# Two halves of each inverse level in one stretch of TensorE, through diagonal and off-diagonal 32x32 blocks, and the norms' rows from two row groups

## What was changed

The first level keeps its two halves. In each of the other four, one step multiplies both halves: for each chunk index the four heads' blocks of half 0 on the diagonal, then those of half 1 one column group further on. Half 1 thus stands on partitions turned by one head after each such level, and after four it is back in its place. The step waits for both halves' matrices. The inverse norms of k and of q stand on different 32-row groups, and their rows are multiplied alternately from the two groups. All engines' step lists are reordered, `scan_s(3, 7)` moves close to the end of the VectorE list, and there are 106 `keep_warm` products, where there were 56.

```diff
-        headsel = sb("headsel", [32, 2 * A, 128])
+        headsel = sb("headsel", [64, 2 * A, 128])
-        rnT = sb("rnT", [2 * A * H, 128])
+        rnT = sb("rnT", [64, 128])
+        rn = sb("rn", [128, 2, 32])
...
-                V.tensor_copy(rs[:, 3, :], rs[:, 1, :]).then_inc(on(k, "rn_ready"), 1)
+                V.tensor_copy(rn[:, :, 0:A * H], rs[:, 1, :].rearrange("p (i n) -> p i n", i=2)).then_inc(on(k, "rn_ready"), 1)
...
-                for i in range(2):
-                    for a in range(A):
-                        t = mm(bank(bank1(k, i))[:, 128 * a:128 * a + 128], headsel[:, A * i + a, :], rnT[:, :])
+                for a in range(A):
+                    for i in range(2):
+                        q = slice(32 * i, 32 * i + 32)
+                        t = T.matmul(bank(bank1(k, i))[:, 128 * a:128 * a + 128], headsel[q, A * i + a, :], rnT[q, :],
+                                     start=True, stop=True, tile_position=(32 * i, 0))
...
-            def level(k, i):
-
-                l, f = i // 2, i % 2
-                eng.wait_ge(on(k, "e_ready"), 10 * nth(k) + i + 1)
-                w = slice(0 if l else 1, 2 if l < LEVELS - 1 else 1)
+            def first_level(k, f):
+
+                eng.wait_ge(on(k, "e_ready"), 10 * nth(k) + f + 1)
                 for g in range(8):
-                    t = mm4(bank(bank1(k, f))[:, 64 * g + 32 * w.start:64 * g + 32 * w.stop], E_[k == 1][:, 8 * f + g, :],
-                            XV[k == 1][:, 8 * f + g, w, :].rearrange("p w i -> p (w i)"))
+                    t = mm4(bank(bank1(k, f))[:, 64 * g + 32:64 * g + 64], E_[k == 1][:, 8 * f + g, :], XV[k == 1][:, 8 * f + g, 1, :])
                 t.then_inc(on(k, "m_ps"), 1)
+
+            def level(k, l):
+
+                eng.wait_ge(on(k, "e_ready"), 10 * nth(k) + 2 * l + 2)
+                n = 2 if l < LEVELS - 1 else 1
+                for g in range(8):
+                    for f in range(2):
+                        for h in range(H):
+                            q, o = slice(32 * h, 32 * h + 32), 32 * ((h + f) % H)
+                            t = T.matmul(bank(bank1(k, f))[o:o + 32, 64 * g:64 * g + 32 * n], E_[k == 1][q, 8 * f + g, :],
+                                         XV[k == 1][q, 8 * f + g, 0:n, :].rearrange("p w i -> p (w i)"), start=True, stop=True, tile_position=(32 * h, o))
+                        if g == 7:
+                            t.then_inc(on(k, "m_ps"), 1)
...
+            keep_warm(7, 4)
             scan_state(1, 0)
-            grams(2, 0)
             scan_solve(1, 0)
             scan_update(1, 0)
-            logits(0)
+            keep_warm(7, 3)
             scan_state(1, 1)
+            keep_warm(7, 5)
+            scan_solve(1, 1)
+            grams(2, 0)
             grams(2, 1)
-            level(2, 0)
-            scan_solve(1, 1)
             scan_update(1, 1)
-            level(2, 1)
-            level(2, 2)
+            keep_warm(7, 4)
+            first_level(2, 0)
+            keep_warm(7, 1)
             scan_state(1, 2)
+            first_level(2, 1)
+            keep_warm(7, 4)
...
```

## What the kernel has to compute

```python
q, k = l2norm(q), l2norm(k); v = v * beta; kb = k * beta    # per head
A = einsum('bhnid,bhnjd->bhnij', kbc, kc)                   # per chunk, 32 x 32
M = eye + tril(A, -1)
u, w = split(triangular_solve(M, concat([vc, kbc])))        # lower, unit diagonal
# scan over the chunks, from S = 0:
attn = tril(q_i @ k_i.T)
u_adj = u_i - w_i @ S
out_i = q_i @ S + attn @ u_adj
S = S + k_i.T @ u_adj
# then: streams of FIRs, v and out mixed by gates, norm, w_o, residual;
# 16 experts of 64 hidden units (top 2) and a shared expert, norm, residual
```

## Baseline

| | before |
|---|---|
| time, median of 3 | 438.12 us (432.44 to 453.87) |
| profiled execution: time, span | 430.76 us, 429.2 us |
| TensorE products busy | 368.8 us (86%), 7005 passes |
| VectorE busy | 262.4 us (61%) |
| ScalarE busy | 174.5 us (41%) |
| mean granted TensorE clock | 0.944 of full speed |
| chain that ended last | TensorE 59%, VectorE 26%, ScalarE 8%, issue 5% |
| of it the 128-row products (L1424) | 44% |
| of it the 32x32 products (L1436) | 12% |

### One profiled run, no edit

One profiled execution on the slowest core, in us unless ns is written; L12 is line 12 of the kernel. 1 busy time (PEld: TensorE's weight loads), 2 busy tenths in 40 slices (PEclk: granted clock), 3 DMA queues, 4 the chain that ended last, 5 costly groups with the idle time before them and its releaser, 6 DMA issues.

```text
span 429.2 us, 15598 instructions
## 1 busy us (share of the span) xinstructions
PE 368.8 (86%) x7005; PEld 254.3 (59%) x7005; DVE 262.4 (61%) x840; ACT 174.5 (41%) x358; POOL 7.3 (2%) x13
## 2 busy tenths in 40 slices
PE   0799995987899757699999999998999998885992
PEld 0366695754587656596546677775666456553552
DVE  3625656572254797653298996539887626877643
ACT  1352262133045624366754234673334673126211
POOL 1000001000001000001000000001000000000000
PEclk9999997999899959799899999999999988999998
DMA  8986007001005100000025000000000000000000
GB/s 240 258 163 112 3 4 125 3 5 29 3 5 99 28 3 5 4 3 2 2 57 92 2 3 5 28 3 2 2 2 6 7 19 0 0 2 24 0 2 24
DMA packets 22105, 14.75 MB, mean 34 GB/s; under 512 B 6748, under 2 KB 20168, under 8 KB 21912
## 3 DMA queue, kind: packets, MB, share of 16 engines
q1 hardware_dynamic: 20968, 12.52, 13.4%
q10 hardware_dynamic: 1072, 1.25, 0.9%
HBM read 11.62 MB, written 2.15 MB: 32 GB/s over the span
## 4 chain that ended last, share of the span: by engine, by line
PE 59%; DVE 26%; ACT 8%; issue 5%; DMA 1%; ACTq 0%; DVEq 0%
PE PS L1424 44%; PE PS L1436 12%; DVE SM L1043 4%; PE PS L1442 2%; DVE rs L851 2%; DVE rs L849 2%; DVE rs L850 2%; DVE x_all L878 2%; DVE ffn L1128 2%; DVE ffn L1114 1%; DVE stat L1014 1%; DVE SM L1046 1%; DMA x_all<-L_attn_hidden_states 1%; DVE st L856 1%; ACT L576 1%
## 5 line engine op out<-in xcount | busy, mean ns | idle before, releaser
L1424 PE MATMUL PS<-x2T,w 128*128 128x512 f32 x128 | 68.4, 638 | 4.9 <-DVE ffn L1114 2.3
L1424 PE MATMUL PS<-xnT,wtap 128*128 128x512 f32 x96 | 48.5, 647 | 1.2 <-ACT xnT L454 1.2
L601 ACT ACTIVATE ffn<-PS 128x512 f32<-128x512 f32 x36 | 21.3, 592 | 55.1 <-PE PS L1424 47.0
L1424 PEld LDWEIGHTS PS<-w,ffn 128*128 128x128 f32 x256 | 32.4, 197 | 9.4 <-issue 4.8
L1436 PE MATMUL PS<-XV,sq 32*32 32x64 f32 (+1 forms) x1920 | 32.3, 224 | 6.7 <-issue 6.2
L1424 PE MATMUL PS<-toep,v 128*128 128x128 f32 (+2 forms) x288 | 37.5, 279 | 0.1
L1424 PE MATMUL PS<-w,ffn 128*128 128x128 f32 x256 | 35.3, 287 | 2.5 <-DVE ffn L1128 2.5
L1424 PEld LDWEIGHTS PS<-toep,v 128*128 128x128 f32 (+1 forms) x288 | 35.0, 191 | 3.6 <-issue 1.9
L1436 PEld LDWEIGHTS PS<-XV,sq 32*32 32x32 f32 x1920 | 28.7, 118 | 10.2 <-issue 8.6
L1424 PEld LDWEIGHTS PS<-x2T,w 128*128 128x128 f32 x128 | 21.2, 196 | 21.7 <-issue 11.4
L1128 DVE TENSOR_TENSOR ffn<-ffn,PS 128x512 f32<-128x512 f32 x36 | 24.5, 683 | 13.6 <-PE PS L1424 10.8
(11 more groups left out here) (191 smaller groups left out, 624.9 us busy)
## 6 DMA issues: line engine op xcount, KB each, us to landing
v<-v_phases SPq DMA_DIRECT2D x16, 288.0 KB, 5.6
x_all<-L_attn_hidden_states ACTq DMA_DIRECT2D x8, 128.0 KB, 7.6
toep<-fir_matrix SPq DMA_DIRECT2D x1, 1024.0 KB, 9.3
w<-L_ffn_W SPq DMA_DIRECT2D x4, 256.0 KB
v_phases<-vP SPq DMA_DIRECT2D x4, 256.0 KB, 3.2
out<-x_all SPq DMA_DIRECT2D x8, 128.0 KB, 2.0
toep<-fir_matrix SPq DMA_DIRECT2D x1, 512.0 KB, 10.0
w<-L_ffn_W SPq DMA_DIRECT2D x1, 512.0 KB
```

The lines of the kernel that those rows point to most:

```text
L601: eng.activation(sg[:, n % 2, :], gate_bank(k, j), ACT.Silu).then_inc(s["sg_ready"], 1)
L1424: return T.matmul(o, lhsT, rhs, start=start, stop=stop)
```

## On the chip

The edit cost 4.5% of the run time.

| | before | after |
|---|---|---|
| time, median of 4 | 445.0 us (432.44 to 453.87) | 457.88 us (450.19 to 460.91) |
| ratio, by each kernel's undisturbed executions | 1 | 1.0449, 95% interval 1.0315 to 1.0584 |
| profiled execution: time, span | 430.76 us, 429.2 us | 460.91 us, 459.1 us |

Executions of one kernel differ by some per cent with the TensorE clock that they were granted: the ratio is taken over the undisturbed ones alone, while the profiled one of after is the slowest of its four, so its 30 us over the profile before overstate the change. What follows is held against other runs of the same lists.

What follows compares the result with a forecast made beforehand. The prediction took TensorE to bound the kernel from about 12 us on. Gains of 4 + 3 + 4 less 4, 7 us, plus 3 us from the reordering, gave 428 us, range 415 to 441 us.

Steps and rivals of the forecast that it cites:

- shorter levels: Levels of 64 columns: two blocks of a row group overlap, 7.8 us less at most, 4 us counted.
- shorter norms' rows: Norms' rows, 16 passes in 2.05 us, should halve on two row groups: 1 us a tile, 3 us counted.
- a higher clock with more dummy products: Second tile's scan, 30 dummies for six: 39.66 us busy would be about 32 at full clock; half counted, 4 us.
- the reordering: All step lists: an estimated 3 us off, since some 7 to 10 us of each stretch is idle on TensorE.
- a charge for the single wait and the dummies: Levels lose the halves' overlap; 50 more dummies take 14 us, most of it in waits: 4 us charged for both.
- The strongest way to the other side: No block overlap, vector work exposed, half the dummies exposed: 18 us more, 456 us; slower by over 2% had chance 0.13.

## Looking back

### Why the prediction was wrong

It forecast 428 us from four gains: shorter levels, shorter norms' rows, a higher clock with more dummy products, and the reordering, less a charge for the single wait and the dummies. The kernel took 457.88 us, 4.5% more than before by the ratio.

**The main cause is the new order of the steps.** With the new lists, dummies and norms' rows, but with each level in two halves with two waits through diagonal blocks, the kernel took 458.03 us (457.15 to 459.98), where the kernel before took 439.73 (431.98 to 450.44) beside it. With the norms' rows alone changed it took 437.70. The step that failed is the term of 3 us gained from the reordering, estimated because TensorE is idle in these stretches: the new lists cost about 18 us by those medians, and 25 us between the quickest executions of each. Idle time in a stretch shows that something is waited for; it doesn't show that other lists wait less. One part stays open: in the new lists the two halves of each level but the first stand one behind the other in every run, also in this one, so how much of the loss would go if other steps stood between them is not shown.

Where the order loses is seen in the traces. From the first scan's start to the second's the kernel before takes 58.4 us and the new lists 69.7 without the new blocks. The scan itself is no longer: from its first state product to the filter behind its last step it takes 38.7 us before and 37.9 after. What lies between that filter and the second scan grew. Only the last level of the second tile stood there, now its last three do. Busy time of that piece in the kernel before, in the kernel after, and in the old lists with one diagonal step for both halves (TensorE first, the clock third from the end):

```profile
119.70:139.40 19.70, 19.67 (x253) 15.96 (x253) 10.51 (x27) 10.13 (x16) 1.12 (x1) 1.00 0.30 55
122.60:152.60 30.00, 28.61 (x521) 24.05 (x517) 13.98 (x37) 14.22 (x21) 1.27 (x1) 0.78 0.27 46
120.00:144.90 24.90, 24.89 (x258) 20.74 (x261) 10.75 (x27) 10.02 (x16) 1.26 (x1) 0.73 0.21 39
```

The wide products that stood between the scan's steps are used up early, and the last steps then follow one another bare. TensorE's products in the kernel after, in that scan's last but one step, and the filter behind the scan; then that filter in the kernel before:

```profile
117.55 0.44 PE L1444 MATMUL PS<-S,kq 32*32 32x32 f32 x16
118.33 0.44 PE L1444 MATMUL PS<-r,XT 32*32 32x32 f32 x16 [0.34 <-DVE r L1000]
119.11 0.44 PE L1444 MATMUL PS<-u,kB 32*32 32x32 f32 x16 [0.34 <-ACT u L540]
...
122.64 4.26 PE L1432 MATMUL PS<-toep,v 128*128 128x128 f32 x18
```

```profile
119.73 2.33 PE L1424 MATMUL PS<-toep,v 128*128 128x128 f32 x18
```

Each step waits twice for a third of a microsecond, a group of 16 passes takes 0.44 us instead of 0.33, and behind the scan 18 passes of a filter take 4.26 us instead of 2.33. That is the half clock: behind the scan it is 0.78, and 1.00 in the kernel before, where a half of a level stands between the scan's last steps. The order is not alone in this. In the old lists with one step for both halves the filter takes 4.26 us too, and nearly the same passes take 24.9 us at 0.73. So of the 10 us that this piece grew by, about 5 can come from putting the halves together and the rest from the levels and other products left for behind the scan; no run parts the two in the new lists.

The last scan takes 47.7 us instead of 37.5. No level stands in it, and it took 46.9 to 48.3 us in every run with the new lists up to it, through turned or diagonal blocks, with one wait or two, and 37.0 to 38.7 in every run with the old lists. These 10 us are the order's alone. The third tile's gate logits now come inside it, behind them ScalarE's table loads and VectorE's weights and first mix, and VectorE's list has the scan's state behind all that. VectorE's timeline in the kernel after:

```profile
319.75 0.22 DVE L1000 TENSOR_TENSOR r<-vB,PS 128x64 f32<-128x64 f32 x1 [0.45 <-PE PS L1444]
323.25 0.28 DVE L1037 SCALAR_TENSOR_TENSOR z<-z,zl 128x112 f32<-128x112 f32 x1 [3.28 <-ACT zl L580]
...
324.81 3.89 DVE L1051 TENSOR_TENSOR SM<-SM,wt 128x3584 f32<-128x3584 f32 x1
...
329.34 0.21 DVE L1006 TENSOR_TENSOR S<-S,PS 128x64 f32<-128x64 f32 x1
```

The state waits from 320 to 329 us behind 3.28 us of idle time and the 3.89 us mix. TensorE's wait for that state, over the last scan, in the kernel after:

```profile
PE PS L1444 <- DVE S L1006: 4.6, 3, 3.3
```

It was 0.4 us before the change. In the kernel before, the same 3.89 us product ran from 290.32, ahead of that scan, while TensorE had the last tile's filters to do. Putting the old lists back only from the last scan on didn't mend it (460.44 us, and 47.0 us for that scan, of which TensorE waited 10.0 behind the same mix), since the filters that had covered the chain were already done. That this cover is the reason is argued from the traces; no run put the filters back.

**The levels.** The mechanism was right and its worth was not. The prediction counted 4 us of 7.8 because one row group might not feed two blocks at once. It does: a level of 64 columns went from 1.99 to 1.47 us, which over twelve levels would be 6.2 us at full clock. The Trainium skill's page "TensorEngine Tiling (Array Packing)", section "Key Properties", says that different tiles can load weights and multiply in parallel, and the shorter level agrees, for two blocks of one row group. But with the turned blocks the granted clock was lower. In a kernel of levels alone they ran at a mean clock of 0.56 to 0.58 where the diagonal ones had 0.93 to 1.00; that kernel doesn't price it, since TensorE stood idle between its levels at either clock. In the old lists with one step for both halves, the four executions with turned blocks had 0.866 to 0.882 and took 458.26 us, the four with diagonal blocks 0.895 to 0.926 and 449.97 us; in the new lists it was 457.88 us against 452.75. The times of these pairs point the same way, but each is within its intervals.

**The single wait.** The prediction charged 4 us for it and the dummies, and this term was too small as well. In the old lists the step for both halves through diagonal blocks lost 3.5% (449.97 us against 435.16 beside it, ratio 1.0351, 1.0231 to 1.047), some 15 us by the medians: between the second scan and the third the scan waited 7 us longer for VectorE, and behind the first scan the clock fell. In the new lists undoing the single wait brought nothing back: 458.03 us. So its cost and the order's don't add up.

**The norms' rows.** 2.05 became 1.16 us, as forecast, but of the 3 us on the path none showed: 437.70 us against 439.73, with ranges that lie over one another.

**The clock and the dummies.** The forecast was that 30 dummies lift the clock of the second tile's scan and give 4 us. They do lift it where they stand: without them it was 0.66 and 0.50 from 160 to 170 us, where the kernel after has 1.00. The step from the clock to the time failed: without those dummies the kernel took 458.53 us, the same. From the second scan to the third the clock was 0.74 with turned blocks and 0.90 with diagonal ones and two waits, 0.83 in the kernel before; even at 0.90 the stretch took 64.5 us, where it had taken 60.4. So these dummies were not the cost that the prediction feared either. With 33 more the kernel took 452.21 us, and the interval of its ratio (1.0179 to 1.0566) doesn't tell it from the kernel after's 1.0449. Of the 50 new dummies 26 stand ahead of the first scan and behind the last and were not taken out alone; with diagonal blocks these stretches were 0.7 and 2.1 us shorter than before the change.

The strongest way to the other side named 456 us, close to the result, but by luck: it had blocks that don't overlap, 0.9 us of vector work exposed in each of 16 levels, and half the dummies exposed. The blocks do overlap, TensorE waited 0.6 us in all for VectorE ahead of these levels, and taking 30 dummies out gave nothing that shows.

### What to carry to other kernels

A change that comes with new lists of steps is two changes: run the new lists with the old products first, and the new products in the old lists, before pricing either. When a clock follows what TensorE does, shortening a small product that stands among waits may be paid back by a lower clock, so price it at both levels from rows. Before moving filler work forward, look for the latency chain that it covers. Two halves of a step that stand apart fill the waits of what lies between them; one step for both does not.

### What the hardware showed that was not expected

- Behind wide products the first turned level took 1.47 us, and after the granted clock had fallen to half, 2.09; the diagonal one took 1.99 at full clock, which it kept at the same waits for copies (1.00).
- With nothing to wait for, TensorE still stood 1.7 to 2.0 us in "issue" after most diagonal levels of 128 passes: 14 such levels took 52 us, more than with a wait for a copy after each (48.3 us). In all six stretches of such levels one level of 64 products took 3.45 to 3.7 us on average, whether its products took 1.47 or 2.09 us.
- The last level, with 32 columns, had 1.31 us on the diagonal and 1.29 through two blocks: at 10 ns a pass, the second block brought nothing.
